# Gate weights split right behind the first moments, and two filler matmuls fewer at the start

**Profile.** The page is one execution under the profiler, slowest core; times in us unless marked ns, Lnnn a source line. Parts: engine busy times, 40 slices in busy tenths (PEclk is TensorE's granted clock), DMA queues, the critical chain, the costliest instruction groups (busy, mean ns, idle before and its releaser), DMA issues.

```text
span 82.8 us, 1975 instructions; the slowest of 8 cores (82.2 to 82.8 us)
## 1 busy us (share of the span) xinstructions
PE 75.8 (92%) x588; PEld 72.2 (87%) x588; DVE 70.9 (86%) x292; ACT 54.6 (66%) x155; POOL 38.6 (47%) x94
## 2 busy tenths in 40 slices
PE   2997999999999999999599988999999999999950
PEld 2996999989999999999489876998999999999840
DVE  0344999899999899998999999999999966886990
ACT  6025597115957999949995889599996647564400
POOL 6160448007802547647875469460589057025100
PEclk9999999999999999999999999999999999999998
DMA  0979700000000000000000000000000100200102
GB/s 18 188 151 317 265 11 0 4 8 0 0 0 0 0 4 8 4 0 0 4 0 0 0 0 8 0 0 0 8 0 0 63 0 0 67 0 0 63 0 63
DMA packets 2233, 2.60 MB, mean 31 GB/s; under 512 B 256, under 2 KB 1840, under 8 KB 2224
## 3 DMA queue, kind: packets, MB, share of 16 engines
q1 hardware_dynamic: 1728, 2.16, 8.5%
q10 hardware_dynamic: 496, 0.33, 2.2%
HBM read 1.96 MB, written 0.52 MB: 30 GB/s over the span
## 4 chain that ended last, share of the span: by engine, by line
PE 75%; DVE 15%; ACT 3%; issue 3%; POOL 1%; DVEq 0%; POOLq 0%
PE O L943 29%; PE Z L911 8%; PE Z L915 8%; PE Z L912 8%; PE O L852 6%; PE TR L875 3%; DVE X L744 2%; DVE OUT L744 2%; PE TR L974 2%; PE AT L967 2%; PE SM L890 2%; PE AT L960 2%; PE AT L962 2%; DVE rcp L805 1%; PE SM L889 1%
## 5 line engine op out<-in xcount | busy, mean ns | idle before, releaser
L943 PE MATMUL O<-w_f,H 128*128 128x128 f32 x252 | 33.3, 278 | 0.5 <-ACT H L568 0.4
L943 PEld LDWEIGHTS O<-w_f,H 128*128 128x128 f32 x252 | 30.5, 191 | 1.6 <-issue 0.5
L568 ACT ACTIVATE H<-Z,pack 128x256 f32<-128x256 f32 x64 | 26.3, 477 | 6.2 <-PE Z L915 5.9
L911 PE MATMUL Z<-y_hi,w_hi 128*128 128x256 f32 x64 | 19.9, 311 | 0.0
L915 PE MATMUL Z<-y_lo,w_hi 128*128 128x256 f32 x64 | 18.1, 283 | 0.0
L912 PE MATMUL Z<-y_hi,w_lo 128*128 128x256 f32 x64 | 18.0, 281 | 0.0
L912 PEld LDWEIGHTS Z<-y_hi,w_lo 128*128 128x128 f32 x64 | 12.2, 190 | 0.0
L911 PEld LDWEIGHTS Z<-y_hi,w_hi 128*128 128x128 f32 x64 | 12.1, 189 | 0.0
L915 PEld LDWEIGHTS Z<-y_lo,w_hi 128*128 128x128 f32 x64 | 12.0, 188 | 0.0
L530 ACT ACTIVATE S<-O,comb 128x128 f32<-128x128 f32 x32 | 9.2, 380 | 3.3 <-PE O L943 2.9
L744 DVE SCALAR_TENSOR_TENSOR X<-O,comb,X 128x128 f32<-128x128 f32 x36 | 10.2, 343 | 0.7 <-PE O L943 0.4
(11 more groups left out here) (102 smaller groups left out, 139.3 us busy)
## 6 DMA issues: line engine op xcount, KB each, us to landing
w_f<-w SPq DMA_DIRECT2D x1, 512.0 KB, 7.5
X<-x SPq DMA_DIRECT2D x3, 128.0 KB, 7.2
out<-OUT SPq DMA_DIRECT2D x3, 128.0 KB, 1.9
w_f<-w SPq DMA_DIRECT2D x2, 128.0 KB, 3.8
w_f<-w SPq DMA_DIRECT2D x1, 256.0 KB, 6.0
att_T<-att_w SPq DMA_DIRECT2D x1, 256.0 KB, 7.4
X<-x ACTq DMA_DIRECT2D x1, 128.0 KB, 4.5
pack<-packed ACTq DMA_DIRECT2D x1, 78.5 KB, 2.8
```

Of the source, the lines that this page charges most:

```text
L568: last = nc.scalar.activation(h_slot(j)[:, toks(k)], z_bank(j)[:, toks(k)], ACT.Relu, bias=b1_col[:, e:e + 1])
L911: nc.tensor.matmul(z, w1_hi[:, e], y_hi[f][:, toks(u)], start=True, stop=False)
L943: last = nc.tensor.matmul(out_bank(j, k)[:, at:at + P], h_slot(j)[:, at:at + P], w2_f[:, PAIR * p + k], start=True, stop=True)
```

**Old kernel.**

| | before |
|---|---|
| time, median of 3 runs | 84.78 us |
| span of the profiled execution, slowest core | 82.8 us |
| spans of the 8 cores | 82.2 to 82.8 us |
| PE busy | 75.8 us (92%) |
| DVE busy | 70.9 us (86%) |
| ACT busy | 54.6 us (66%) |
| chain that ended last, PE share | 75% |

**Task.**

```python
def ffn(x, gate_w, gate_b, w1, b1, w2, b2):          # 8 experts, the best 2 of each token
    scores = x @ gate_w + gate_b
    topk_s, topk_i = top_k(scores, 2)
    comb = zeros_like(scores).at[arange(n)[:, None], topk_i].add(topk_s)
    h = maximum(einsum('nd,edh->neh', x, w1) + b1, 0)
    eo = einsum('neh,ehd->ned', h, w2) + b2
    return einsum('ne,ned->nd', comb, eo)

x = x + 0.5 * ffn(layernorm(x), ...)
x = x + attention(layernorm(x), ...)                 # token mixing, a scan over the tokens
x = x + 0.5 * ffn(layernorm(x), ...)
```

**Patch.**

`gatew.0` moves in ORDER from behind `w1hi.1` to right behind `mom0.0`. `BUSY` has one matmul fewer behind the moments and one fewer behind the first transposes. The jobs of the experts get new numbers (0, 1, 2, 3, 4, 5 become 0, 2, 4, 6, 1, 3, and so on), which are only names: the sequence of the other steps is the same. The code can now also form jobs of one expert over two units; `WIDE_PAIRS` is empty, so there are none. The ring `S` has four slots for three, and each fold has a buffer of its own. The matmuls of one `down` job now run expert by expert for every job, where only the last one did.

```diff
-S_RING = 3
+S_RING = 4
-BUSY = {"ident": 5, "x": 0, "stats": 1, "moments": 3, "rstd": 1, "turn": 3}
-SCALED = (((), (1,), (0, 1), (0, 1)), ((0,), (0, 1), (0,), (1,)))
+BUSY = {"ident": 5, "x": 0, "stats": 1, "moments": 2, "rstd": 1, "turn": 2}
+WIDE_PAIRS = (((), ()), ((), ()))
 ORDER = """
-stat0.0 mom0.0 rstd0.0 zero.0 norm0.0 w1hi.0 w1lo.0 yT0.0 hi0.0 lo0.0 w1hi.1 gatew.0 stat0.1 score0.0 w1lo.1 b2hi.0
-up.0 mom0.1 sc0.0 rstd0.1 w1hi.2 best0.0 up.1 w1hi.3 w1lo.2 relu.0 w1lo.3 up.2 comb0.0 relu.1 norm0.1 cs0.0 up.3
+stat0.0 mom0.0 gatew.0 rstd0.0 zero.0 norm0.0 w1hi.0 w1lo.0 yT0.0 hi0.0 lo0.0 w1hi.1 stat0.1 score0.0 w1lo.1 b2hi.0
+up.0 mom0.1 sc0.0 rstd0.1 w1hi.2 best0.0 up.2 w1hi.3 w1lo.2 relu.0 w1lo.3 up.4 comb0.0 relu.2 norm0.1 cs0.0 up.6
...
-        fold = sb("fold", [P, S_RING, UNIT])
+        fold = sb("fold", [P, max(1, len(f_uses)), UNIT])
...
             def down(j):
...
-                steps = [(k, c) for k in range(PAIR) for c in range(TILES)] if j == LAST else [(k, c) for c in range(TILES) for k in range(PAIR)]
-                for k, c in steps:
-                    if j == LAST and (k, c) == (1, 0):
+                for b, (_, e) in enumerate(blocks_of(j)):
+                    if j == LAST and b == TILES:
```

More of the change, by code:

```diff
@@ L40 @@
-up.0 mom0.1 sc0.0 rstd0.1 w1hi.2 best0.0 up.1 w1hi.3 w1lo.2 relu.0 w1lo.3 up.2 comb0.0 relu.1 norm0.1 cs0.0 up.3
[L41 to L53, removed]
-sh1.1 rstdL.3 norm1.1 negL.3 scanA.2 cT1.0 rcp1.2 cC1.0 fold.16 yT1.1 tanh.2 r.2 hi1.1 shL.3 rcp0.2 join.16 normL.3
@@ L55 @@
[L55 to L59, removed]
@@ L60 @@
-wa.24 up.27 cs1.2 norm1.3 sum.23 cT1.2 fold.24 down.26 relu.27 join.24 cC1.2 yT1.3 bias1.2 store.1 down.27 hi1.3 xb1.2
-relu.25 lo1.3 sum.26 up.29 score1.3 relu.29 up.28 sc1.3 best1.3 down.29 relu.28 comb1.3 sum.27 cs1.3 up.30 waD.29
-cT1.3 down.25 cC1.3 relu.30 fold.29 down.28 sum.25 join.29 bias1.3 up.31 xb1.3 store.2 down.30 sum.28 relu.31 sum.30
+stat0.0 mom0.0 gatew.0 rstd0.0 zero.0 norm0.0 w1hi.0 w1lo.0 yT0.0 hi0.0 lo0.0 w1hi.1 stat0.1 score0.0 w1lo.1 b2hi.0
+up.0 mom0.1 sc0.0 rstd0.1 w1hi.2 best0.0 up.2 w1hi.3 w1lo.2 relu.0 w1lo.3 up.4 comb0.0 relu.2 norm0.1 cs0.0 up.6
@@ new lines @@
+b2lo.0 relu.4 stat0.2 zero.1 yT0.1 cT0.0 stat0.3 down.0 hi0.1 mom0.2 cC0.0 lo0.1 relu.6 rstd0.2 vectors.0 bias0.0 up.3
+mom0.3 xb0.0 wrh.0 rstd0.3 sum.0 down.6 relu.3 score0.1 norm0.2 rsum.0 sc0.1 down.2 sum.6 yT0.2 up.1 best0.1 hi0.2
+sum.2 down.3 comb0.1 down.4 cs0.1 waD.3 lo0.2 cT0.1 fold.3 up.7 sum.4 cC0.1 relu.1 score0.2 join.3 relu.7 up.8 sc0.2
+x1b.0 statL.0 bias0.1 up.5 relu.8 momL.0 best0.2 xb0.1 rstdL.0 down.1 norm0.3 relu.5 comb0.2 normL.0 up.10 sum.1 y2T.0
+down.8 y2.0 relu.10 rsumC.0 diff.0 down.7 mix_k.0 wa.8 mix_v.0 kv.0 mix_r.0 sum.7 fold.8 down.5 dec.0 cs0.2 yT0.3
@@ new lines @@
+join.8 sum.5 cT0.2 up.14 hi0.3 down.10 relu.14 ev.0 statL.1 up.12 lo0.3 tanh.0 wa.10 momL.1 scanB.0 rstdL.1 up.11 negL.1
+scanA.0 cC0.2 up.13 relu.12 fold.10 rcp1.0 bias0.2 r.0 shL.1 join.10 normL.1 down.12 rcp0.0 relu.11 xb0.2 y2T.1 up.9
+rr.0 y2.1 relu.13 sum.12 diffP.1 score0.3 down.14 relu.9 x1b.1 sc0.3 mix_v.1 wkvrP.0 down.11 best0.3 mix_k.1 comb0.3
+kv.1 mix_r.1 wa.11 cs0.3 sum.14 o.0 dec.1 fold.11 x2.0 down.9 stat1.0 join.11 statL.2 tanh.1 cT0.3 mom1.0 up.15
+momL.2 cC0.3 ev.1 rstd1.0 wa.9 neg1.0 scanB.1 down.13 scanA.1 sh1.0 rstdL.2 norm1.0 rcp1.1 relu.15 fold.9 yT1.0
@@ new lines @@
+negL.2 r.1 rcp0.1 hi1.0 shL.2 bias0.3 join.9 normL.2 down.15 lo1.0 xb0.3 y2T.2 rr.1 up.18 y2.2 sum.13 diffP.2
+score1.0 relu.18 up.16 wkvrP.1 mix_k.2 mix_v.2 kv.2 x1b.2 relu.16 mix_r.2 sum.15 o.1 dec.2 up.20 x2.1 x1b.3 sc1.0
+down.16 stat1.1 relu.20 best1.0 mom1.1 statL.3 rstd1.1 comb1.0 down.20 neg1.1 ev.2 wa.16 momL.3 cs1.0 scanB.2 up.22
+sh1.1 rstdL.3 norm1.1 negL.3 scanA.2 cT1.0 rcp1.2 cC1.0 fold.16 yT1.1 tanh.2 r.2 hi1.1 shL.3 rcp0.2 join.16 normL.3
+bias1.0 down.18 lo1.1 xb1.0 y2T.3 rr.2 score1.1 y2.3 sum.18 relu.22 up.19 diffP.3 wkvrP.2 up.17 mix_k.3 relu.19
@@ new lines @@
+mix_v.3 kv.3 sc1.1 relu.17 mix_r.3 sum.20 tanh.3 o.2 dec.3 up.21 x2.2 best1.1 down.19 stat1.2 relu.21 mom1.2 comb1.1
+down.17 rstd1.2 ev.3 wa.19 neg1.2 scanB.3 up.23 sh1.2 scanA.3 norm1.2 fold.19 down.22 rcp0.3 wa.17 cs1.1 yT1.2 join.19
+rcp1.3 r.3 hi1.2 cT1.1 down.21 fold.17 cC1.1 lo1.2 relu.23 rr.3 up.28 join.17 sum.22 bias1.1 wkvrP.3 up.24 relu.28
+xb1.1 store.0 o.3 sum.21 relu.24 score1.2 up.26 x2.3 sc1.2 down.24 stat1.3 best1.2 mom1.3 down.23 comb1.2 rstd1.3
+wa.24 up.30 cs1.2 norm1.3 sum.23 cT1.2 fold.24 down.28 relu.30 join.24 cC1.2 yT1.3 bias1.2 store.1 down.30 hi1.3 xb1.2
@@ L63 @@
+relu.26 lo1.3 sum.28 up.27 score1.3 relu.27 up.25 sc1.3 best1.3 down.27 relu.25 comb1.3 sum.30 cs1.3 up.29 waD.27
+cT1.3 down.26 cC1.3 relu.29 fold.27 down.25 sum.26 join.27 bias1.3 up.31 xb1.3 store.2 down.29 sum.25 relu.31 sum.29
 down.31 sum.31 store.3
@@ L78, in macaron_kernel @@
     UNITS = T // UNIT
+    HALVES = UNITS // 2
     TT = T // P
@@ L82, in macaron_kernel, with ffn, place, is_wide @@
     order = parse(ORDER)
-    LAST = 2 * UNITS * PAIRS - 1
-    def split(j):
-        return j // (UNITS * PAIRS), j // PAIRS % UNITS, j % PAIRS
+    JOBS = 2 * PAIRS
+    LAST = 2 * HALVES * JOBS - 1
+    BLOCKS = PAIR * TILES
+    def ffn(j):
+        return j // (HALVES * JOBS)
+    def place(j):
+        return j // (HALVES * JOBS), j // JOBS % HALVES, j % JOBS // 2, j % 2
+    def is_wide(j):
+        f, half, p, _ = place(j)
+        return p in WIDE_PAIRS[f][half]
+    def units_of(j):
+        _, half, _, n = place(j)
+        return [2 * half, 2 * half + 1] if is_wide(j) else [2 * half + n]
+    def experts_of(j):
+        _, _, p, n = place(j)
+        return [PAIR * p + n] if is_wide(j) else [PAIR * p, PAIR * p + 1]
+    def blocks_of(j):
+        return [(t, e) for e in experts_of(j) for u in units_of(j) for t in range(u * TILES, (u + 1) * TILES)]
     def scaled(j):
-        f, u, p = split(j)
-        return p in SCALED[f][u]
+        return ("wa", j) in order or ("waD", j) in order
     def summed(f, u):
-        return [j for s, j in order if s == "sum" and j // PAIRS == f * UNITS + u]
+        return [j for s, j in order if s == "sum" and ffn(j) == f and u in units_of(j)]
     def joined(f, u):
-        return [i for s, i in order if s == "join" and i // PAIRS == f * UNITS + u]
+        return [i for s, i in order if s == "join" and ffn(i) == f and u in units_of(i)]
     def nth(name, i):
@@ L123, in macaron_kernel @@
     s_uses = [j for s, j in order if s in ("wa", "waD")]
+    f_uses = [j for s, j in order if s == "fold"]
     x_t = x.rearrange("(u p c) d -> p u c d", p=P, c=TILES)
@@ L336, in s_slot, with sum_table, joins_before, join_count @@
             return s_uses.index(j) % S_RING
-        def sums(j):
-            f = split(j)[0]
-            mine = [i for s, i in order if s == "sum" and split(i)[0] == f]
-            return PAIR * TILES * mine.index(j)
+        def sum_table(f):
+            table, count, last = {}, 0, {}
+            for s, j in order:
+                if s == "sum" and ffn(j) == f:
+                    before = []
+                    for n, (t, _) in enumerate(blocks_of(j)):
+                        before.append(last.get(t, 0))
+                        last[t] = count + n + 1
+                    table[j] = (count, before)
+                    count += BLOCKS
+            return table, last
+        sum_tables = [sum_table(f) for f in range(2)]
+        def sums(j):
+            return sum_tables[ffn(j)][0][j][0]
+        def joins_before(i, u):
+            count, last = 0, 0
+            for s, j in order:
+                if s == "join":
+                    for v in units_of(j):
+                        if (j, v) == (i, u):
+                            return count, last
+                        count += 1
+                        if ffn(j) == ffn(i) and v == u:
+                            last = count
+        def join_count(i, u):
+            return joins_before(i, u)[0] + 1
         def weighed(j):
             return (scaled_dve, nth("waD", j)) if ("waD", j) in order else (scaled_made, nth("wa", j))
+        def s_emptied(j):
+            return (join_made, join_count(j, units_of(j)[-1])) if is_wide(j) else (fold_made, nth("fold", j))
         def o_emptied(j):
@@ L349, in o_emptied @@
                 return weighed(j)
-            return sum_step[split(j)[0]], sums(j) + PAIR * TILES
+            return sum_step[ffn(j)], sums(j) + BLOCKS
         def ffn_made(f, u):
-            return sum_step[f], sums(summed(f, u)[-1]) + PAIR * TILES
+            return sum_step[f], max(sum_tables[f][1][t] for t in tiles(u))
         EMPTIED_BY = {"x2": x2_made, "rsumC": r_sum_made, "rr": rr_made}
@@ L467, in fold_pair, with join_outputs @@
                 pool.wait_ge(*weighed(j))
-                nc.gpsimd.tensor_tensor(fold[:, n % S_RING], S[:, n % S_RING, 0:UNIT], S[:, n % S_RING, UNIT:2 * UNIT],
```

(99 more changed lines are left out.)

**Outcome.** The kernel needs nearly the same time, 0.33% less.

| | before | after |
|---|---|---|
| time, median of 20 runs each | 84.80 us | 84.42 us |
| ratio after to before, 95% interval | | 0.9967 (0.9951 to 0.9983) |
| span of the profiled execution, slowest core | 82.8 us | 82.4 us |
| spans of the 8 cores | 82.2 to 82.8 us | 81.6 to 82.4 us |

The kernel became 0.28 us faster by the ratio (84.80 x 0.0033), between 0.14 and 0.42 us; the two medians lie 0.38 us apart.

The account below looks back on a forecast made before the run. A start chain of latencies was taken to shift the nearly full PE and DVE work behind it. 0.44 plus 0.29 gives 0.73 us at the scores, ACT allows 0.56, expected 0.55: 84.78 to 84.23, rounded 84.25 us, range 83.85 to 84.75.

Parts of the forecast that it names:

- One matmul fewer ahead of the transposes: 0.44 us: Start, PE's queue before the transposes: dropping one matmul without a result saves two weight loads of 0.22 us, 0.44 us.
- The gate split moved: 0.29 us: Start, before the first scores: splitting gate weights while DVE waits for the inverse deviation lets scores start 0.29 us earlier.
- At most 0.56 us at the first relu, because ACT's weight split waits for its DMA: First relu: ACT's split of third weights waits for a DMA until 8.43 us, so ACT gains at most 0.56 us.
- The new numbers, the fourth slot of S and the order inside a down job change nothing on the chain: Rest of the change, beyond the start: these three parts were claimed to change nothing on the chain.
- The rival: fewer matmuls, PE at full rate later: Start, PE: full rate comes later, costing about 1 us, ending at 85.25 us; chance of slower by over 0.3%: 0.12.

**Why the prediction was right, and where its terms missed.**

The prediction was 84.25 us, 0.55 less than before, with a range of 83.85 to 84.75 and 0.70 for faster. Measured were 84.42 us and 0.28 us less by the ratio (0.14 to 0.42). The direction and the main cause were right; two terms were mis-sized, and one cost was taken as nothing.

**The main cause.** The kernel is faster because unit 0, the first 256 tokens, gets through its start sooner: from the arrival of x to the first scores 4.01 us in place of 4.80, mean of the cores. From 14 us on, both kernels run in parallel to within 0.1 us. Each part was run alone: the gate split moved alone took 0.23 us off (ratio 0.9973, 0.9950 to 0.9995), the two matmuls fewer alone 0.17 us (0.9980, 0.9957 to 1.0003, which just includes no change).

**One matmul fewer ahead of the transposes: 0.44 us.** The forecast took two weight loads of 0.22 us. With the two matmuls fewer alone the transposes start 0.46 us earlier behind x (2.48 against 2.94 us, means of the cores). Right, but only where PE is still at half rate: there the transposes start 2.90 us or more behind x in the kernel before. On core 6 of that kernel, whose last load at half rate starts at 5.00 us, they start at 2.44 with all the matmuls in place, and there was nothing to gain. How many cores are so differs from profile to profile, so the mean does too: with all the matmuls in place it was 2.94 us, and 2.82 with the gate split moved alone.

**The gate split moved: 0.29 us.** This counted from the end of the low half to the end of the split. Alone, with all the matmuls in place, it gave 0.42 us from transposes to scores (1.86 to 1.44). The scores had started 0.15 us behind the end of the split and now start 0.05 us behind the low half: the way from a released wait to the matmul is also part of the term. Too small by 0.13 us.

**At most 0.56 us at the first relu, because ACT's weight split waits for its DMA.** From x to the first relu 0.55 us was gained (6.24 to 5.69). Right in the mean, but read from one core, and the time is that of the slowest. In the changed kernel the first relu waits for the loads on five of eight cores: ACT splits b2 and the third expert weights first, as they land. On the slowest core b2 landed at 8.09 us and the weights at 8.52, and the first relu starts at 9.17 where PE would have allowed 8.77. The latest that PE would have allowed on any core is 8.85, and from the first relu to the end all cores take the same 73.2 us. So this floor under the first relu costs the slowest core 0.3 us of this profile, an estimate. With the two matmuls fewer alone, one core's scores started at 7.24 us, and yet its first relu at 9.65. How much the floor costs at the end was not isolated by a run. With w2 and the loads behind it held back until the third part of w1 had landed, the floor was gone, but w2 then landed as late as 12.7 us and x of units 2 and 3 as late as 13.4. The kernels with and without the change both took 1.0098 of the one before, which leaves open 0.4 us either way. Leaving the load of w2 out did not move the floor (8.09 us against 7.99 for the third part of w1); the loads behind it moved up.

**"The new numbers, the fourth slot of S and the order inside a down job change nothing on the chain".** The sentence holds for what it names, by all that the traces show. It overlooked the rewritten step of DVE that adds the weighted outputs of the experts: in the code it waits for the second expert matmuls (the down job) first and for the bias sum second, where it was the other way round. From the first relu to the end the changed kernel takes 73.21 us in the mean, the one before 73.11, and the changed kernel with only this order put back 73.02 to 73.16 on its four cores with the higher granted clock (0.995 to 1.000). That is 0.1 us of the forecast 0.55, at every core alike. In the traces the wait that is written first rides on the add itself, and the one written last is an instruction of its own ahead of it, on its own line of the code. The bias sum is what is ready last here. In the changed kernel its wait is written last and so is the separate one: the add starts 0.08 us behind that instruction, and 0.51 us behind the start of the bias sum. With the order put back the add itself carries this wait and starts 0.44 us behind, as in the kernel before. The Trainium skill, Perfetto Trace Analysis, Identifying Dependency Chains, says that an instruction which waits on several engines may have extra wait instructions inserted ahead of it; the trace agrees, with one of 0.02 us at 12.30 us on core 2 of the changed kernel.

**The rival: fewer matmuls, PE at full rate later.** It did not happen in this profile. The last weight load at half rate (0.33 us) starts at 5.00 to 7.37 us in the kernel before and at 4.32 to 6.60 us in the one after. The Trainium skill, TensorE: Matmul & The Clock Gate, Part 1, says that the number of slow matmuls at a kernel's start varies from run to run. The traces agree: within one execution it differs by over 2 us from core to core, whatever was left out. A small piece of the rival is real: when the start is shorter, the scores can come before PE has its full rate. In the changed kernel this hit no core, but in each of three other profiles with the change in it (the later loads held back, the order of the waits put back, w2 not loaded) there is one core where it took 0.66 to 0.76 us from the first scores to the first expert matmul, in place of 0.47.

Put together: 0.55 us at the first relu, less 0.10 us for the order of the waits, is 0.45 us in the mean of the cores, just above the upper end of what was measured (0.42; the medians lie 0.38 apart). The likely rest is that the time goes by the core that the loads hold up longest; no run isolated it.

**What to carry to other kernels.**

When a start made of latencies gets shorter, look up on every core when each load lands and how far behind it its user starts; the next floor is the slowest core's, not that of the core in the profile. In a step with two waits, look in the trace which of them became an instruction of its own: here it was the one written last, so the wait that is fulfilled last belongs first in the code. A refactoring that comes along with a change wants its waits read in order, not only its arithmetic.

**What the runs showed of the hardware that was not expected.**

- Holding back w2 and three more loads until the third part of w1 had landed brought that part in 0.7 us earlier (7.30 against 7.99 us), but leaving out w2 alone, with the other loads issued as they came, brought nothing (8.09 us). The Trainium skill, DMA: Bandwidth & Descriptors, Two DMAs through the same engine are not ordered, says that within one queue of one DMA engine descriptors start in order but are pipelined. Were the order of starting all that counts, a load issued behind would take nothing from the one ahead; the runs with held loads show that it does. Without w2 there was still traffic behind, as x of unit 2 moved up from about 10 us to 7.8 to 9.0; whether that made the difference was not tried.
- The held loads are late out of proportion: w2 lands at 10.4 to 12.7 us where it had landed at 8.9 to 10.1, and x of unit 2 at 11.0 to 13.0 us, where it was 9.7 to 10.5. The DMA engines run dry between the two groups: on core 3 of the changed kernel with held loads they are idle from 7.0 to 8.4 us.
- A separate wait instruction takes 0.02 us by itself, but the add behind it starts 0.07 us later than when the add carries the same wait (0.51 against 0.44 us behind the start of the bias sum, on every core).
- Matmuls without a result ahead of a latency chain cost it something only while PE is at half rate: in the kernel before it is 2.90 us and more from x to the transposes on seven cores, whose last load at half rate starts at 5.45 us or later, and 2.44 on core 6, where it starts at 5.00.
